# A row tensor laid out with 36 KB from row to row in place of 32 KB

## The chip, the cores and the metric

The kernel runs on the 8 NeuronCores of one Trainium2 chip, as two dies of four cores each. The metric is the device time of the slowest core, in microseconds (us): 841.88 us as the median of 3 runs (841.67 to 842.82). All numbers are float32.

## The reference

```python
deg = adj.sum(axis=1)                    # adj: 8192 x 8192
dis = (deg + 1e-8) ** -0.5
a_norm = dis[:, None] * adj * dis[None, :]
h = a_norm @ x                           # x: 8192 x 256
y = x + (h @ W.T + b)                    # W: 256 x 256
out = (y - mean(y)) / sqrt(var(y) + 1e-5)    # over the 256 features
```

Each output row needs one row of the matrix, but scaled by the degrees (row sums) of all 8192 nodes.

## The kernel before, in words

**Who does what.** Each core makes 1024 output rows. It loads its own 1024 matrix rows transposed, as 64 panels of 128 x 1024 ("columns"), which go into the matrix product. The degrees of the 7168 nodes of the other cores it computes itself: it also loads those 7168 rows, as 56 row panels (`FAR`) of 128 rows x 8192 numbers, and only sums them. Nothing passes between cores. So a core's input is about 235 MB of rows, and some 42 MB of columns with the matching 128 x 256 blocks of x beside them: 36 MB in the far transfers and 5 MB in the two of its own panels.

**The row transfers.** A row of 8192 float32 is 32 KB. `rows` in HBM holds [56 panels, 128 partitions, row]. SyncE (SP) loads a panel in two halves (`CHUNKS = 2`): a chunk is 128 partitions x 4096 numbers, so one run of 16 KB from each of 128 rows, 2048 KB in all. The last panel is cut into five pieces (16, 8, 4, 2 and 2 KB a row, `LAST_WIDTHS`). That makes 115 row transfers (line 218). They go round a ring of four slots (`row_ring`, `SLOTS = 4`): before chunk n is issued, SP waits until ScalarE (line 216) and VectorE (line 217) have summed chunk n - 4.

**The column transfers.** ScalarE issues them on its own queue, four far panels at a time: `far_colx` holds for each partition 4 x (1024 + 256) numbers, 20 KB in one run, and the runs of the 128 partitions lie one behind another. There are 14 of these transfers, the last issued at 700.6 us, after which rows alone are loaded. The panels of its own come first, as two transfers of the same form on SP's queue.

**What is done with a chunk.** ScalarE sums the left half of it (line 303, a copy with an accumulator), VectorE the right half (line 361). The parts give the degree (VectorE, line 367), GpSimd takes it to the power -0.5 (line 246), ScalarE scales the block of x with it (line 313), and TensorE multiplies the 128 x 1024 panel with the scaled block into PSUM (line 434). So panel j of the product waits for both chunks of rows j. GpSimd adds up the columns of its own rows (line 242) for the own degrees.

**The end.** The last three panels take another way: x of these is multiplied with W early on, and when the last degree is there, only 16 short matmuls (line 481) are left, then the layer norm's statistics (line 397), the normalising (lines 340 and 414) and four output transfers (line 224).

**The order** is written out by hand, engine by engine; nothing is planned by a tool. The change touches the declaration of `rows` (line 88) and the host's preparation of it (line 506); line 218, which reads it, stays as it is:

```python
sp.dma_start(row_ring[:, n % SLOTS, 0:columns.stop - columns.start],
             rows[j, :, half * CHUNK + columns.start:half * CHUNK + columns.stop])
```

Of the kernel before, what the change touches and what calls it, by code (L numbers as in the profile page):

```python
# [25 lines left out]
F32 = mybir.dt.float32  # L26
# [4 lines left out]
P = 128  # L31
N = 8192
# [4 lines left out]
FAR = N // P - OWN  # L37
# [5 lines left out]

CHUNKS = 2
CHUNK = N // CHUNKS


LAST_WIDTHS = (CHUNK, CHUNK // 2, CHUNK // 4, CHUNK // 8, CHUNK // 8)
SLOTS = 4
# [17 lines left out]
def chunks_of(j):  # L67

    widths = LAST_WIDTHS if j == FAR - 1 else (CHUNK,) * CHUNKS
    starts = [sum(widths[:c]) for c in range(len(widths))]  # L70
    return [(j * CHUNKS + c, start // CHUNK, slice(start % CHUNK, start % CHUNK + width))
            for c, (start, width) in enumerate(zip(starts, widths))]
# [12 lines left out]
def build_program():  # L85
    nc = bass.Bass("TRN2", target_bir_lowering=False)

    rows = nc.dram_tensor("rows", [FAR, P, N], F32, kind="ExternalInput").ap()
    own_colx = nc.dram_tensor("own_colx", [OWN_LOADS, P, OWN // OWN_LOADS, COLX], F32, kind="ExternalInput").ap()
    far_colx = nc.dram_tensor("far_colx", [FAR // TOGETHER, P, TOGETHER * COLX], F32, kind="ExternalInput").ap()  # L90
    tail_xt = nc.dram_tensor("tail_xt", [P, TAIL, HALVES, P], F32, kind="ExternalInput").ap()
# [5 lines left out]
    with ctx:  # L97
        def sb(name, shape):
            return ctx.enter_context(nc.sbuf_tensor(name, shape, F32))
# [3 lines left out]

        row_ring = sb("row_ring", [P, SLOTS, CHUNK])
        col_ring = sb("col_ring", [P, COL_SLOTS, TOGETHER * COLX])
# [103 lines left out]
        def _(sp):  # L209
# [3 lines left out]
            for j in range(FAR):  # L213
                for n, half, columns in chunks_of(j):
                    if n >= SLOTS:
                        sp.wait_ge(act_summed, n - SLOTS + 1)
                        sp.wait_ge(dve_summed, n - SLOTS + 1)  # L217
                    sp.dma_start(row_ring[:, n % SLOTS, 0:columns.stop - columns.start], rows[j, :, half * CHUNK + columns.start:half * CHUNK + columns.stop])\
                        .then_inc(rows_in[n % SLOTS], 16)
# [299 lines left out]
```

## Time and profile before

| | before |
|---|---|
| median of 3 runs | 841.88 us |
| profiled execution, its own time | 842.57 us |
| its span (first to last instruction, slowest core) | 841.0 us |
| spans of the 8 cores | 837.7 to 841.0 us |
| instructions on a core | 3045 |
| busy: TensorE / VectorE / ScalarE / GpSimd | 369.5 / 279.8 / 256.2 / 193.6 us |
| bytes moved by a core's DMA engines | 278.48 MB |
| mean rate over the span | 331 GB/s |

The profile is of one execution. PE is TensorE (PEld its weight loads), DVE VectorE, ACT ScalarE, POOL GpSimd, SP SyncE; a q behind a name is the engine's queue of instructions. q1 is the DMA queue that SP issues to, q10 that of ScalarE. In the strips the span is cut into 40 equal slices of 21 us. MB are 10^6 bytes in the profile; KB are 1024 bytes. Rows of the trace that carry the argument follow further down, in numbered groups.

### The profile page before, as it was taken

The page shows a single profiled execution, that of the slowest core. Times are in us where ns is not written, and L with a number is a line of the kernel's source. Part 1 is how long each engine was busy: PE and PEld are TensorE (multiplying, and loading weights), DVE is VectorE, ACT ScalarE, POOL GpSimd, SP SyncE. Part 2 cuts the span into 40 slices and gives each one's busy share as a digit, 9 for nine tenths or more (in the row PEclk, how much of TensorE's full clock was granted, in tenths as well). Part 3 has the DMA queues.
Part 4 walks back from the last instruction along what each step waited for, and adds up shares of the span by engine and source line. Part 5 has one row for each costly group of instructions (what it writes and reads, how often), then busy time and mean ns, then how long its engine had stood idle before and what let it go on. Part 6 is the DMA issues. An engine that isn't in the chain of part 4 may idle for free.

```text
span 841.0 us, 3045 instructions; the slowest of 8 cores (837.7 to 841.0 us)
## 1 busy us (share of the span) xinstructions
PE 369.5 (44%) x612; PEld 158.2 (19%) x612; DVE 279.8 (33%) x195; ACT 256.2 (30%) x307; POOL 193.6 (23%) x136
## 2 busy tenths in 40 slices
PE   0205253342534352524326334526344354359876
PEld 0102121111211121201112111102111121124355
DVE  0233342332432423423333323233233333334344
ACT  0112332332332423423323323233233233353344
POOL 0874211221121212112211212121112121350001
PEclk9956666665765766675866767666666576679977
DMA  8999999999999999999999999999999999999993
GB/s 258 332 330 332 327 337 340 337 338 334 339 340 339 340 337 339 343 337 344 337 323 342 342 339 343 342 341 338 338 338 342 345 339 340 342 338 344 342 335 131
DMA packets 19892, 278.48 MB, mean 331 GB/s; under 512 B 2208, under 2 KB 2336, under 8 KB 3488
## 3 DMA queue, kind: packets, MB, share of 16 engines
q1 hardware_dynamic: 17424, 241.18, 84.9%
q10 hardware_dynamic: 2448, 37.09, 13.1%
q14 instruction: 15, 0.12, 0.0%
q8 instruction: 5, 0.08, 0.0%
HBM read 277.22 MB, written 1.05 MB: 331 GB/s over the span
## 4 chain that ended last, share of the span: by engine, by line
DMA 88%; DVE 8%; another core or an unknown queue 1%; issue 1%; PE 0%; POOL 0%; SPq 0%; ACT 0%; POOLq 0%; DVEq 0%; ACTq 0%
DMA row_ring<-rows 88%; DVE sums L361 8%; PE ps L481 0%; DVE res_mean L379 0%; POOL rstd L277 0%; POOLq L97 0%; SPq L212 0%; ACT row_ring L303 0%; DVE res_mean L381 0%; DVEq L360 0%; POOL dis L246 0%; SPq L217 0%; ACT res L340 0%; DVE stats L397 0%
## 5 line engine op out<-in xcount | busy, mean ns | idle before, releaser
L434 PE MATMUL ps<-col_ring 128*128 128x512 f32 x424 | 311.2, 902 | 428.2 <-ACT col_ring L313 428.2
L361 DVE TENSOR_REDUCE sums<-row_ring 128x1 f32<-128x2048 f32 (+2 forms) x115 | 256.4, 2230 | 510.2 <-DMA row_ring<-rows 510.1
L303 ACT ACTIVATE row_ring<-row_ring 128x2048 f32<-128x2048 f32 (+2 forms) x115 | 214.5, 1865 | 541.2 <-DMA row_ring<-rows 541.0
L434 PEld LDWEIGHTS ps<-col_ring 128*128 128x128 f32 x424 | 120.5, 299 | 617.5 <-issue 617.5
L246 POOL TENSOR_TENSOR dis<-deg,minus_half 128x1 f32<-128x1 f32 x56 | 32.7, 584 | 608.5 <-DVE deg L367 608.5
L242 POOL TENSOR_TENSOR col_sum<-col_sum,col_ring 128x1024 f32<-128x1024 f32 x56 | 131.0, 2339 | 5.4 <-DMA col_ring<-far_colx 4.6
L434 PE MATMUL ps<-own 128*128 128x512 f32 x64 | 27.6, 592 | 0.0
L313 ACT ACTIVATE col_ring<-col_ring,dis 128x256 f32<-128x256 f32 x53 | 26.1, 493 | 3.8 <-POOL dis L246 3.8
L303 ACT ACTIVATION_READ_ACCUMULATOR row_ring<-row_ring 128x1 f32 x115 | 21.4, 186 | 0.0
L444 PE MATMUL ps<-wt_sb,xt_sb 128*128 128x256 f32 x12 | 4.4, 542 | 34.7 <-DVE wt_sb L352 34.7
L434 PEld LDWEIGHTS ps<-own 128*128 128x128 f32 x64 | 12.2, 190 | 15.3 <-issue 15.3
L255 POOL TENSOR_TENSOR col_sum<-col_sum,own 128x1024 f32<-128x1024 f32 x6 | 14.6, 2431 | 0.9
L481 PE MATMUL ps<-tail_y,col_ring 128*128 128x256 f32 x48 | 13.3, 440 | 0.8 <-ACT tail_y L313 0.6
L348 DVE TENSOR_REDUCE wt_mean<-wt_sb 128x2 f32<-128x512 f32 x1 | 0.7, 686 | 31.6 <-DMA xt_sb<-tail_xt 31.6
L481 PEld LDWEIGHTS ps<-tail_y,col_ring 128*128 128x128 f32 x48 | 10.5, 222 | 3.5 <-issue 1.7
L367 DVE TENSOR_REDUCE deg<-sums 128x1 f32<-128x5 f32 (+1 forms) x56 | 8.9, 158 | 6.2 <-DVE sums L361 0.5
L303 ACT ACT_TABLE_LOAD x1 | 1.3, 1283 | 31.4 <-DMA row_ring<-rows 31.4
L444 PEld LDWEIGHTS ps<-wt_sb,xt_sb 128*128 128x128 f32 x12 | 3.3, 288 | 35.3 <-issue 34.6
L469 PE MATMUL ps<-wt_sb,h_t 128*128 128x256 f32 x32 | 7.6, 398 | 1.9 <-DVE h_t L375 1.9
L251 POOL TENSOR_TENSOR col_sum<-own 128x1024 f32<-128x1024 f32 x1 | 2.3, 2337 | 21.9 <-DMA own<-own_colx 21.9
L469 PEld LDWEIGHTS ps<-wt_sb,h_t 128*128 128x128 f32 x32 | 6.3, 198 | 3.6 <-issue 2.7
L258 POOL TENSOR_TENSOR res<-own,bias_sb 128x2048 f32<-128x2048 f32 x1 | 4.5, 4500 | 0.0
(37 smaller groups left out, 46.0 us busy)
## 6 DMA issues: line engine op xcount, KB each, us to landing
row_ring<-rows SPq DMA_DIRECT2D x111, 2048.0 KB, 24.6
col_ring<-far_colx ACTq DMA_DIRECT2D x13, 2560.0 KB, 19.1
own<-own_colx SPq DMA_DIRECT2D x2, 2560.0 KB, 18.3
col_ring<-far_colx ACTq DMA_DIRECT2D x1, 2176.0 KB, 17.4
row_ring<-rows SPq DMA_DIRECT2D x1, 1024.0 KB, 17.8
out<-res SPq DMA_DIRECT2D x4, 256.0 KB, 2.6
row_ring<-rows SPq DMA_DIRECT2D x1, 512.0 KB, 13.0
row_ring<-rows SPq DMA_DIRECT2D x2, 256.0 KB, 5.1
```

The costliest lines, as they stand in the source:

```text
L242: pool.tensor_tensor(col_sum[:, :], col_sum[:, :], col(j), ALU.add).then_inc(col_sum_done, 1)
L246: pool.tensor_tensor(dis[:, OWN + j:OWN + j + 1], deg[:, OWN + j:OWN + j + 1], minus_half[:, 0:1], ALU.pow).then_inc(dis_done, 1)
L255: pool.tensor_tensor(col_sum[:, :], col_sum[:, :], own[:, t, 0:OWN_ROWS], ALU.add)\
L258: pool.tensor_tensor(res[:, :, :], own[:, :, OWN_ROWS:COLX], bias_sb[:, None, :].to_broadcast([P, OWN, D]), ALU.add).then_inc(residual_don ...
L303: act.activation(part, part, ACT.Copy, accum_out=sums[:, j, 1 + 2 * c:2 + 2 * c])\
L313: act.activation(scaled, scaled, ACT.Copy, scale=dis[:, OWN + j:OWN + j + 1]).then_inc(x_scaled, 1)
L361: dve.tensor_reduce(sums[:, j, 2 + 2 * c:3 + 2 * c], row_ring[:, n % SLOTS, width // 2:width], AX_X, ALU.add).then_inc(dve_summed, 1)
L367: dve.tensor_reduce(deg[:, OWN + j:OWN + j + 1], sums[:, j, 0:1 + 2 * len(chunks_of(j))], AX_X, ALU.add).then_inc(deg_done, 1)
L434: ins = pe.matmul(h_ps(h, i), x[:, h * P:(h + 1) * P], columns[:, i * BANK:(i + 1) * BANK], start=first, stop=last)
L444: ins = pe.matmul(xw_ps[:, k, :], xt_sb[:, k, h, :], wt_sb[:, h, :], start=h == 0, stop=h == HALVES - 1)
L469: pe.matmul(out_ps[t], h_t[:, h, t * P:(t + 1) * P], wt_sb[:, h, :], start=h == 0, stop=False)
L481: ins = pe.matmul(out_ps[t], col(MAIN + k)[:, t * P:(t + 1) * P], tail_y[:, k, :], start=False, stop=k == TAIL - 1)
```

## The change

`rows` is declared with 9216 numbers to a row in place of 8192: each row of 32 KB has 4 KB behind it that no transfer reads. The host pads the array with zeros. The slices that line 218 takes are the same, so the same 16 KB runs are loaded into the same places; only the distance between the starts of the 128 runs of a transfer becomes 36 KB in place of 32 KB, and a panel takes 4.5 MB of HBM in place of 4 (MB of 1024 KB). The other tensors stay.

```diff
 CHUNKS = 2
 CHUNK = N // CHUNKS
+PITCH = N + 1024
...
-    rows = nc.dram_tensor("rows", [FAR, P, N], F32, kind="ExternalInput").ap()
+    rows = nc.dram_tensor("rows", [FAR, P, PITCH], F32, kind="ExternalInput").ap()
...
-            "rows": np.ascontiguousarray(far_rows),
+            "rows": np.pad(far_rows, ((0, 0), (0, 0), (0, PITCH - N))),
```

## Rows read from the trace of the kernel before

**Rows 1.** The cores: span and mean granted clock of TensorE, and each die's median.
```profile
core 0: 838.6 us, clock 0.700
...
core 2: 837.7 us, clock 0.716
...
core 7: 841.0 us, clock 0.703
```

**Rows 2.** The page of core 7: DMA strips, all packets, and packets, MB, engine share by queue.
```profile
DMA  8999999999999999999999999999999999999993
GB/s 258 332 330 332 327 337 340 337 338 334 339 340 339 340 337 339 343 337 344 337 323 342 342 339 343 342 341 338 338 338 342 345 339 340 342 338 344 342 335 131
DMA packets 19892, 278.48 MB, mean 331 GB/s; under 512 B 2208, under 2 KB 2336, under 8 KB 3488
...
q1 hardware_dynamic: 17424, 241.18, 84.9%
q10 hardware_dynamic: 2448, 37.09, 13.1%
```

**Rows 3.** The chain of work that ended last, by line, core 7.
```profile
DMA row_ring<-rows 88%; DVE sums L361 8%; PE ps L481 0%; DVE res_mean L379 0%; POOL rstd L277 0%; POOLq L97 0%; SPq L212 0%; ACT row_ring L303 0%; DVE res_mean L381 0%; DVEq L360 0%; POOL dis L246 0%; SPq L217 0%; ACT res L340 0%; DVE stats L397 0%
```

**Rows 4.** Groups of instructions: busy us, mean ns, idle us before them and its releaser.
```profile
L434 PE MATMUL ps<-col_ring 128*128 128x512 f32 x424 | 311.2, 902 | 428.2 <-ACT col_ring L313 428.2
L361 DVE TENSOR_REDUCE sums<-row_ring 128x1 f32<-128x2048 f32 (+2 forms) x115 | 256.4, 2230 | 510.2 <-DMA row_ring<-rows 510.1
L303 ACT ACTIVATE row_ring<-row_ring 128x2048 f32<-128x2048 f32 (+2 forms) x115 | 214.5, 1865 | 541.2 <-DMA row_ring<-rows 541.0
...
L246 POOL TENSOR_TENSOR dis<-deg,minus_half 128x1 f32<-128x1 f32 x56 | 32.7, 584 | 608.5 <-DVE deg L367 608.5
```

**Rows 5.** The timeline of core 7's end: start us, duration us, instruction.
```profile
828.41 0.42 ACT L303 ACTIVATE row_ring<-row_ring 128x256 f32<-128x256 f32 x1 [0.26 <-DMA row_ring<-rows]
828.42 0.42 DVE L361 TENSOR_REDUCE sums<-row_ring 128x1 f32<-128x256 f32 x1 [0.35 <-DMA row_ring<-rows]
...
836.63 1.81 SPq L224 DMA_DIRECT2D out<-res  x4
```

**Rows 6.** DMA issues: KB of each, and median us from issue to landing.
```profile
row_ring<-rows SPq DMA_DIRECT2D x111, 2048.0 KB, 24.6
...
row_ring<-rows SPq DMA_DIRECT2D x1, 1024.0 KB, 17.8
...
row_ring<-rows SPq DMA_DIRECT2D x1, 512.0 KB, 13.0
row_ring<-rows SPq DMA_DIRECT2D x2, 256.0 KB, 5.1
```

**Rows 7.** SP: ns of an issue (minimum/median/maximum), and its wait for slots.
```profile
L218 SPq DMA_DIRECT2D row_ring<-rows x115: 327/328/1670, 2.0 to 825.6; - x115
...
SPq L216 <- ACT row_ring L303: 736.1, 111, 29.5
```

**Rows 8.** The DMA view of core 7 from 100 to 700 us.
```profile
DMA packets 13599, 203.27 MB, mean 339 GB/s; under 512 B 1508, under 2 KB 1508, under 8 KB 1508
...
q1 hardware_dynamic: 12146, 176.92, 87.1%
q10 hardware_dynamic: 1440, 26.22, 12.9%
```

**Rows 9.** The DMA view of core 7 from 760 to 800 us.
```profile
DMA packets 938, 13.66 MB, mean 342 GB/s; under 512 B 104, under 2 KB 104, under 8 KB 104
...
q1 hardware_dynamic: 937, 13.65, 100.4%
```

**Rows 10.** The DMA view of core 7 from 20 to 60 us.
```profile
DMA packets 1006, 13.22 MB, mean 330 GB/s; under 512 B 128, under 2 KB 168, under 8 KB 296
...
q10 hardware_dynamic: 488, 5.68, 42.9%
```

**Rows 11.** The rate strip of core 2, the slice of 349 third from the end.
```profile
GB/s 268 334 333 331 336 336 335 344 340 334 341 343 334 340 341 336 343 343 338 342 338 341 342 343 341 343 336 339 343 340 342 340 342 337 340 343 336 349 330 137
```

**Rows 12.** Core 7 from 60 to 100 us: busy by engine, clock, DMA share, GB/s.
```profile
60.00:100.00 40.00, 16.81 (x22) 6.76 (x23) 14.24 (x9) 11.48 (x14) 15.21 (x8) 0.59 1.01 332
```

## The prediction

> **What bounds the kernel now.** I read the cores first [rows 1]. All eight end within 3.3 us of each other (837.7 to 841.0), so the slowest, core 7, can stand for the rest, and a gain must come to every core to count. Its two strips of 40 slices come next [rows 2]: the 16 DMA engines are at nine tenths or more from the second slice to the last but one, while the core takes in 323 to 345 GB/s. The chain of waits says the same from the other side [rows 3]: 88% of the span is the transfer of a row chunk, 8% the sum of a chunk on VectorE, which lies on the chain only because a ring slot must be summed before it is loaded again. The groups of instructions show how far the engines are from being the limit [rows 4]: VectorE sat 510.1 us and ScalarE 541.0 us waiting for row chunks to land, and TensorE's 311.2 us of far matmuls followed 428.2 us of idling for the scaling that a landed row releases. So the time is bytes divided by the rate at which HBM and the DMA engines hand them over.
>
> The end of the program is a short serial tail: the last chunk's two sums start at 828.41 and 828.42, the first output transfer is issued at 836.63, and the span ends at 841.0 [rows 5]. That is some 12.6 us in which no input moves, and the change doesn't touch it.
>
> **The change, part by part.** It alters no engine's instructions. The 115 row transfers (111 of 2048 KB, one of 1024, one of 512, two of 256) [rows 6] keep their destination, their byte counts, their waits and their place in SP's queue. What moves is the distance in HBM between the starts of the runs of one transfer, from 32 KB to 36 KB. Three parts have to be priced.
>
> First, issuing. A row issue takes SP 328 ns at the median [rows 7], and SP issues 115, or 37.7 us of an 841 us span, in turn waiting 736.1 us for ScalarE to free a slot [rows 7]. Before and after, the source is 128 equal runs at one fixed step, so neither the number of packets nor the issue should differ: q1 moved 17424 packets [rows 2], and I expect exactly these. Cost 0. Even 100 ns more on each issue would hide: with four slots a transfer lands 24.6 us after its issue at the median [rows 6], while a slot's worth of data moves in 2.10 MB / 339 GB/s = 6.2 us, so about four transfers stand in the queue and the engines have work during an issue.
>
> Second, bytes. The added 4 KB per row is unread. The bytes stay 56 rows x 128 x 32 KB = 234.88 MB in the row transfers, of 278.48 MB in all [rows 2]. Cost 0.
>
> Third, the rate of the row transfers, the only term that can move. At 339 GB/s, the mean of 100 to 700 us [rows 8], these 234.88 MB take 692.9 us, so each per cent of their rate is worth 6.9 us. No row shows a 36 KB step, so I bound it by the other layouts that the trace does show:
>
> - The column transfers have runs of 20 KB lying one behind another (a step of 20 KB, so they start at multiples of 4 KB, as the padded rows will). By shares of the 16 engines per MB, q1, nearly all rows, costs 84.9% / 241.18 MB = 0.352% per MB and q10, nearly all columns, costs 13.1% / 37.09 MB = 0.353% [rows 2]. Two layouts without anything in common come out equal within 0.3%. In 100 to 700 us alone it is 87.1 / 176.92 = 0.492 and 12.9 / 26.22 = 0.492 [rows 8]: the same again.
> - By stretches, rows alone (760 to 800 us, q10 absent) ran at 342 GB/s [rows 9], the 13% column mix at 339 [rows 8], and 20 to 60 us, where q10 holds 42.9% of the engines, at 330 [rows 10]. So the 32 KB step is found in the fastest stretch, not in the slowest. Part of the 330 belongs to the small constants (296 of its 1006 packets under 8 KB [rows 10]), so it isn't clean evidence against 4 KB multiples.
> - The upper end of the rate that any row shows over a slice of 21 us is 349 GB/s, on core 2 [rows 11]. Were the rows at 349 in place of 339, they would take 673.0 us, 19.9 less.
> - The lower end: taking all of the 330 against 342 to be the price of the column layout, its own rate would be about 342 - 12 / 0.429 = 314 GB/s, and rows at that rate would take 748.0 us, 55 more. The milder reading, rows at the mixed 330, is 711.8 us, 18.9 more.
>
> The value I take is no change of rate, because the row nearest to the question, the per-byte comparison of two layouts in one stretch of 600 us, gives no difference. The ends -19.9 and +18.9 go into the range; +55 is kept as the far end outside it.
>
> The sum is made for the profiled execution, 842.57 us, which is the 841.0 us span and 1.6 us around it, and lies 0.7 us above the median of the three runs, 841.88. Issue 0, bytes 0, rate 0: 842.6 for that execution, and less 0.7 on the scale of the median 841.9 us.
>
> A sentence of the Trainium skill bears on how much can be gained at all: HBM Reference, Specifications, gives about 358 GB/s as a core's share of its stack with both cores of a pair streaming. An estimate from that page: with rows at 358 they would take 656.1 us, 36.8 less, and the trace's steady 339 is 95% of that share, so little is lost to any cause.
>
> **Rival 1: the 32 KB step does cost, and the padding frees it (faster).** The 16 DMA engines of a core walk through runs whose starts differ by multiples of a power of two. If such runs queue up at the same part of the memory, a step of 36 KB spreads them. For it: the rate wavers between 323 and 345 from slice to slice [rows 2] while the engines stay busy, so packets are slowed by something shared, and a single slice reached 349 [rows 11]. Against it: the columns with their other step gain nothing per byte [rows 2, 8], and rows alone are the fastest stretch [rows 9]; though in a mix the rows' queueing may hold back the columns too, so this is not proof. Half of the way to 349 gives 344 GB/s, 682.8 us, 10.1 less: 831.8 us. All of it is 822.0.
>
> The Trainium skill has this as a rule (DMA: Bandwidth & Descriptors, Latency and other measured facts, on HBM row pitch): copies with a row pitch of 512 KiB ran at 207 GB/s where a pitch padded by 4 KB gave 214, and larger powers of two lost far more. An estimate from that page, with its whole 3.3% given to the rows: 22.7 us less, 819.2; its smallest pitch is 16 times this kernel's, and no row here shows the effect.
>
> **Rival 2: runs at 4 KB phases are worse (slower).** If the tensor itself starts on one, each 16 KB run now starts at a multiple of 16 KB and is one aligned block. With the padding three of four runs straddle a boundary of 16 KB and touch two blocks where they touched one; the theory is that the memory pays for each block touched. It decides from the first row transfer on, in all 115. For it: the stretches with more column traffic, whose runs also start at multiples of 4 KB, are the slower ones, 330 and 332 against 342 [rows 8, 9, 10, 12]. Against it: the per-byte equality [rows 2, 8]. Price: half of the way to 330, 334.5 GB/s, is 702.2 us, 9.3 more: 851.2 us; all of it is 860.8.
>
> **Rival 3: the change reaches no DMA (same).** If the transfer were cut otherwise for the new step, the packets would show it. Cut in half, q1 would show some 14,000 more of them. I hold this at 1 in 100 and count it with the forecast.
>
> Were the rows faster, nothing else is late next: with 10.1 us less, VectorE still has some 500 us of waits for rows and ScalarE 530 [rows 4], and the pool's column adds have 608.5 us of waits beside them [rows 4]. So a gain in rate arrives whole, and so does a loss.
>
> **How the numbers follow.** No change of rate 0.39 (rival 3 within), faster by rival 1 0.34, slower by rival 2 0.27. A measurement of this kernel tells 0.2%, 1.7 us, from no change, which is a quarter of a per cent of the rows' rate; the forecast's own case is 840.2 to 843.6. In rival 1 I expect anything down to 822 and in rival 2 anything up to 861, the small effects likelier than the large. Leaving about one in ten at either side, the range is 826 to 856 us.
>
> **What would show it.** Right: q1 with 17424 packets again, 100 to 700 us at 339 GB/s within one, and the equality of the two queues per MB kept. Rival 1: above 341 in that stretch, above 344 in 760 to 800 us, and a median landing below 24.6 us. Rival 2: below 337, and q1's share per MB above q10's. The forecast is wrong if the span moves by over 1.7 us with the tail of 12.6 us unchanged; it is wrong in its reasoning if the span stays but both the rate and the tail moved.

## The result, and the profile after

| | before | after |
|---|---|---|
| median us, 31 runs each | 841.22 | 843.15 |
| lowest to highest | 838.48 to 844.55 | 840.4 to 848.6 |
| profiled execution, its own time | 842.57 | 841.81 |
| its span, slowest core | 841.0 | 840.3 |

The ratio after to before is 1.0023, 95% interval 1.0012 to 1.0033: 1.9 us slower, at the edge of what this kernel's measurement tells from no change. A program on all eight cores runs in one of two states, and every ratio here compares runs in the faster one, where all runs but two of the 2 MB kernel were. The profiled execution of after is the shorter of the two, so the profile can't show where those 1.9 us are. What it can show is whether the layout changed the flow of the data.

The page of the changed kernel (slowest core, 6): busy shares and rates in 40 slices, all packets, and the two queues with packets, MB and share of the 16 engines.

```profile
DMA  9999999999999999999999999999999999999992
GB/s 273 332 334 333 337 338 333 340 338 338 338 340 340 340 340 345 337 344 338 338 334 343 340 339 344 337 340 345 341 342 342 344 340 334 346 335 342 340 330 102
DMA packets 19892, 278.48 MB, mean 331 GB/s; under 512 B 2208, under 2 KB 2336, under 8 KB 3488
...
q1 hardware_dynamic: 17424, 241.18, 84.6%
q10 hardware_dynamic: 2448, 37.09, 12.8%
```

Against [rows 2]: the packets and bytes of both queues are the same to the last one, the mean is 331 GB/s as before, and the slices between the first and the last waver from 330 to 346, where they wavered from 323 to 345. The chain of waits, by line, is again 88% row transfers [rows 3]:

```profile
DMA row_ring<-rows 88%; DVE sums L362 7%; PE ps L482 1%; DVE res_mean L380 0%; POOLq L98 0%; POOL rstd L278 0%; SPq L213 0%; DVEq L361 0%; ACT row_ring L304 0%; ACT res L341 0%; SPq L218 0%; DVE stats L398 0%; SPq L219 0%; ACT tail_y L314 0%
```

The steady stretch, 100 to 700 us, that answers to [rows 8], and behind it SP's issues of rows, with their ns (minimum, median, maximum), that answer to [rows 7]:

```profile
DMA packets 13646, 203.89 MB, mean 340 GB/s; under 512 B 1517, under 2 KB 1517, under 8 KB 1517
...
q1 hardware_dynamic: 12193, 177.54, 87.0%
q10 hardware_dynamic: 1440, 26.22, 12.5%
```

```profile
L219 SPq DMA_DIRECT2D row_ring<-rows x115: 327/328/682, 2.0 to 823.8; - x115
```

340 GB/s in place of 339, and 328 ns an issue as before. One core can differ from another by as much as the effect, so I took all eight. In this stretch the cores of before ran at 339 or 340, those of after at 338 to 340. The trace also holds the moment at which each transfer landed: over the eight cores, the last row landing came at 826.1 us on average before and 826.0 after, and from there to the end of the span it was 12.9 and 12.8 us.

On core 6 alone the end looks longer than in [rows 5]: the last sum starts at 826.56 and the span ends at 840.3, 13.7 us in place of 12.6.

```profile
825.43 8.49 PE L482 MATMUL ps<-tail_y,col_ring 128*128 128x256 f32 x29
826.56 0.42 DVE L362 TENSOR_REDUCE sums<-row_ring 128x1 f32<-128x256 f32 x1 [0.29 <-DMA row_ring<-rows]
...
831.01 0.43 DVE L398 BATCH_NORM_STATS2 stats<-ps 128x6 f32<-128x256 f32 x1 [2.46 <-PE ps L482]
```

In this timeline (start us, duration, instruction) the rows of the last two panels landed close together, so TensorE was still at the last panel but one when the last degree was ready, and the statistics waited 2.46 us for it, where the wait on the core of [rows 5] was 1.04 us. That is how data happens to arrive in one execution, not a price of the layout: the mean over the cores didn't move.

### The profile page after: what moved, and what is told of

Its sections match the earlier page's. It is cut to its first block, busy times and chain, and to the rows that moved or that the text cites. A ratio compares the mean times of both kernels' runs of the same rounds, so it can differ in the third digit from the quotient of the medians.

```text
span 840.3 us, 3045 instructions; the slowest of 8 cores (837.1 to 840.3 us)
## 1 busy us (share of the span) xinstructions
PE 362.2 (43%) x612; PEld 157.0 (19%) x612; DVE 279.1 (33%) x195; ACT 256.2 (30%) x307; POOL 193.7 (23%) x136
## 3 DMA queue, kind: packets, MB, share of 16 engines
q1 hardware_dynamic: 17424, 241.18, 84.6%
q10 hardware_dynamic: 2448, 37.09, 12.8%
## 4 chain that ended last, share of the span: by engine, by line
DMA 88%; DVE 8%; another core or an unknown queue 1%; PE 1%; issue 1%; SPq 0%; ACT 0%; POOLq 0%; POOL 0%; DVEq 0%; ACTq 0%
DMA row_ring<-rows 88%; DVE sums L362 7%; PE ps L482 1%; DVE res_mean L380 0%; POOLq L98 0%; POOL rstd L278 0%; SPq L213 0%; DVEq L361 0%; ACT row_ring L304 0%; ACT res L341 0%; SPq L218 0%; DVE stats L398 0%; SPq L219 0%; ACT tail_y L314 0%
## 5 line engine op out<-in xcount | busy, mean ns | idle before, releaser
L435 PE MATMUL ps<-col_ring 128*128 128x512 f32 x424 | 304.2, 884 | 432.6 <-ACT col_ring L314 432.6
```

The source lines that it names most:

```text
L435: ins = pe.matmul(h_ps(h, i), x[:, h * P:(h + 1) * P], columns[:, i * BANK:(i + 1) * BANK], start=first, stop=last)
```

## The experiments

Each run was timed against the kernel before on the same chip, in four groups (the forecast's and three more), and the last three ran on three different chips. In the four groups before took 841.2, 830.5, 841.1 and 828.1 us. So only ratios are compared between groups.

**The 36 KB layout again, and its two sizes taken apart.** The change gives 36 KB steps and moves three of four runs off a multiple of 16 KB, counted from the array's first byte (where in HBM that byte lies is not known). Two edits separate these: a start 4 KB later with the old step, and a step of 48 KB with the old phase.

> The changed kernel once more, 36 KB from row to row, as the yardstick of this group. Three theories. Phase: runs that start at multiples of 4 KB instead of 16 KB cost the 0.23% seen, so about +1.9 us. Step: the longer step costs, some 0.5 us per KB of step, so +1.9 us as well. Nothing: the layout doesn't matter and the 0.23% is drift between groups of runs, so within 0.1% of before. A ratio of 1.001 to 1.004 keeps the first two.

Measured: 830.08 against 830.53 us, ratio 0.9994 (0.9983 to 1.0005). No slowdown on this chip.

```diff
-    rows = nc.dram_tensor("rows", [FAR, P, N], F32, kind="ExternalInput").ap()
+    rows_flat = nc.dram_tensor("rows", [FAR * P * N + 1024], F32, kind="ExternalInput").ap()
+    rows = rows_flat[1024:1024 + FAR * P * N].rearrange("(j p n) -> j p n", p=P, n=N)
```

> The rows stay 32 KB apart, but the whole tensor is read from 4 KB behind its start, so each 16 KB run starts 4 KB later than before. Phase theory: each run straddles a 16 KB boundary, +1.9 us or up to a third more (all runs straddle, where with 36 KB three of four did): +1.9 to +2.6. Step theory: 0. Nothing: 0.

Measured: 834.65 us, 1.0049 (1.0035 to 1.0063), +4.1 us. This is more than the phase theory gave, while the 36 KB layout beside it lost nothing.

```diff
+    rows = nc.dram_tensor("rows", [FAR, P, N + 4096], F32, kind="ExternalInput").ap()
```

> 48 KB from row to row: the step grows four times as much as in the change, and every run starts at a multiple of 16 KB as before. Phase theory: 0. Step theory at 0.5 us per KB: +7.7 us, ratio 1.009. Nothing: 0.

Measured: 829.77 us, 0.9994 (0.9984 to 1.0004). The step theory expected 1.009 and falls.

```diff
+    rows = nc.dram_tensor("rows", [FAR, CHUNKS, P, CHUNK], F32, kind="ExternalInput").ap()
...
-rows[j, :, half * CHUNK + columns.start:half * CHUNK + columns.stop]
+rows[j, half, :, columns.start:columns.stop]
```

> The rows are stored by chunks, so a transfer reads one unbroken block of 2 MB, 16 KB from run to run. Phase theory: 0. Step theory: -7.7 us, ratio 0.991. Nothing: 0. If the scattered layout of both kernels cost what separates the rows-only rate of 342 GB/s from the single best slice of 349, about -14 us.

Measured: 835.19 us, 1.0054 (1.0041 to 1.0068), slower, +4.7 us. All four expectations missed. An unbroken block of 2 MB to a transfer isn't the best form of it.

**Where the offset run loses.** Its rate between 100 and 700 us is 344 or 345 GB/s on every core where the 36 KB run had 343 to 345, so the flow isn't slower. By 800 us a core had taken in 273.6 MB of its 277.5 on average with the offset and 273.4 with the 36 KB layout (summed over the packets of the eight cores). These are both kernels' rates in 40 slices of 1 us from 788 to 828 us, the digits above them the share of time in which the DMA engines are busy. First the 36 KB layout, slowest core:

```profile
DMA  9989989997999999899997432450000000001995
GB/s 344 377 319 344 360 344 344 377 360 279 377 360 344 360 328 319 270 344 311 307 295 268 168 125 86 104 195 0 0 0 0 0 8 0 0 8 53 383 383 229
```

Then the 4 KB offset:

```profile
DMA  9899999998999997998168310171003600000000
GB/s 410 311 311 328 393 311 328 344 344 311 336 377 328 311 410 279 311 360 377 82 131 352 139 61 37 53 242 41 25 25 68 225 2 0 0 0 8 0 0 8
```

The first keeps most engines busy until 809 us and has its last rows in by 815. The second drops to one tenth at 807, picks up for a piece and dribbles on until 820 us: most engines have nothing left, and a few still have old work. The trace gives for each transfer the 16 moments at which its DMA engines landed. Between the first and the last of the 16 there are, on average over the transfers 21 to 105 and the eight cores, 7.3 us before the change, 6.0 after it, 5.4 in the 36 KB run of this group and 11.1 with the offset. It is two engines that lag and not all. With the offset 14 of the 16 have landed 3.6 us after the first, the fifteenth comes at 7.1 and the last at 11.1; in the 36 KB run these are 4.2, 4.6 and 5.4 us.

The ring of four slots (24.8 us from issue to landing at the median) hides such a lag as long as the others have a next transfer. At the end the transfers are short and soon there is none. Before the last small piece is issued, SP waits until the chunk four before it is summed, and that needs all 16 landings. Of this chunk 14 parts were there at 804.7 us and the last at 814.0, so the last piece was issued at 816.5; with 36 KB the times were 807.7, 809.0 and 811.5 (means over the cores). So the last row landed at 819.1 us against 814.2.

The dense layout is another case. Its landings are 8.0 us apart, but without a jump at the last two, and by 800 us it was 0.7 MB behind the 36 KB run, some 2 us at 344 GB/s. Its last row landed at 818.5 us, 4.3 later, so about half of the loss lies in the flow and half in the end. What makes it so is open.

**Is it the offset, or where the array lies?**

```diff
+    rows_flat = nc.dram_tensor("rows", [FAR * P * N + 1024], F32, kind="ExternalInput").ap()
+    rows = rows_flat[0:FAR * P * N].rearrange("(j p n) -> j p n", p=P, n=N)
```

> The same tensor size as in the run with the offset (one flat array, 4 KB longer than the rows), but the 4 KB lie behind the last row and the reading starts at the first byte, so every run's place is that of the kernel before. The offset run was 0.49% slower (+4.1 us), with the 16 DMA engines of a transfer landing some 11 us apart where before they were 7. If the 4 KB start did that: 0 here. If it was the other size or declaration (the array put elsewhere in HBM): +4 us again.

Measured: 840.54 against 841.11 us, 1.0002 (0.999 to 1.0013), landings 6.3 us apart. So the other size and declaration cost nothing, and the 4 KB start did it. The offset itself wasn't run on this chip, but its repeat below is on a third chip.

**Does any step cost?** Nothing so far had shown that a step can matter at all. For the next three, each partition's rows of several panels stand one behind another: 64 panels in the first (shown), the same with 1024 unread numbers behind them in the second, 16 panels in the third.

```diff
+    rows_all = nc.dram_tensor("rows", [1, P, 64 * N], F32, kind="ExternalInput").ap()
...
+rows_all[j // 64, :, j % 64 * N + half * CHUNK + columns.start:j % 64 * N + half * CHUNK + columns.stop]
```

> The rows are stored by partition: partition p holds its row of panel 0, 1, 2 ... one behind another, in 64 places of which 56 are used, so the 128 runs of a transfer lie 2 MB apart. Theory that the layout hardly matters: within 0.5%, 826 to 835 us. Theory that a step of a large power of two makes the runs queue at one part of HBM (the Trainium skill, DMA: Bandwidth & Descriptors, Latency and other measured facts, 164 GB/s at 2 MB against 214): an estimate from that page is 693 us x (214 / 164 - 1) = +211 us for the rows, over 1000 us.

> As with 2 MB from run to run, with 4 KB of padding behind each partition's 64 places, so the step is 2 MB and 4 KB. If 2 MB is slow by the runs' queueing and padding spreads them: back to 828 to 835 us. If 2 MB is slow for its mere distance: as slow as the 2 MB run. If neither is slow: both within 0.5% of before.

> The same with groups of 16 panels: 512 KB from run to run. Theory that layout hardly matters: 826 to 835 us. Power-of-two theory: between, an estimate from the same page (207 GB/s against 214) is 3.3% of the rows' time or +23 us, 853 us.

Measured, against 841.11 us: 2 MB 1616.98 us, 1.9203 (1.9148 to 1.9258); 2 MB and 4 KB 867.05 us, 1.0316 (1.0299 to 1.0334); 512 KB 887.89 us, 1.0544 (1.0519 to 1.057). The first result is far over the estimate that was made for it, over 1000 us. The stretch from 100 to 700 us of the 2 MB kernel:

```profile
DMA packets 6971, 104.18 MB, mean 174 GB/s; under 512 B 783, under 2 KB 783, under 8 KB 783
...
q1 hardware_dynamic: 6181, 90.02, 94.0%
q10 hardware_dynamic: 785, 14.11, 5.9%
```

of the 512 KB kernel:

```profile
DMA packets 12905, 193.08 MB, mean 322 GB/s; under 512 B 1436, under 2 KB 1436, under 8 KB 1436
...
q1 hardware_dynamic: 11454, 166.76, 87.2%
q10 hardware_dynamic: 1440, 26.22, 12.3%
```

and of the one with 2 MB and 4 KB:

```profile
DMA packets 13281, 198.67 MB, mean 331 GB/s; under 512 B 1471, under 2 KB 1471, under 8 KB 1471
...
q1 hardware_dynamic: 11829, 172.33, 86.9%
q10 hardware_dynamic: 1440, 26.22, 12.6%
```

At 2 MB the engines are busy all the time, and the rows' packets take 2.5 times as long per byte as the columns'. What tells it is the share per MB: rows 94.0 / 90.02 = 1.044, columns 5.9 / 14.11 = 0.418 in the same stretch. At 512 KB it is 0.523 against 0.469, at 2 MB and 4 KB 0.504 against 0.481. The columns, whose layout stayed, aren't dragged along. These layouts also change which addresses successive transfers read, but the kernel with 2 MB and 4 KB has the same order and gets most of the loss back, so it is the step that does it. For 512 KB no padded run was made.

The last kernel's remaining 3.2% is mostly a lower rate: 331 GB/s where the run with the 4 KB behind, on the same chip, had 337 to 341. By 800 us it was 7.2 MB behind that run, some 21 us of the 26.6 by which its last row landed later. The rest falls at the end; its landings are 11.2 us apart, but they thin out gradually over the last four engines (6.5, 7.6, 9.1 and 11.2 us after the first) and don't jump as with the offset.

The Trainium skill (DMA: Bandwidth & Descriptors, Latency and other measured facts, on HBM row pitch) has copies between HBM tensors slower at row pitches of a large power of two, 207 GB/s at 512 KiB and 164 at 2 MiB, and at the full 214 again when 4 KB pad a pitch of 4 MiB. These runs agree in kind, but not in the sizes. An estimate from that page gives 23 us at 512 KB and 211 us at 2 MB; measured were 47 and 776 us. After padding the 2 MB step by 4 KB, 3.2% stayed. That the runs queue up at one part of HBM is not shown by any run; what is shown is that the exact step, and not the mere distance, makes the loss.

**Where it begins, and the repeats.** The last group ran the 36 KB layout and the 4 KB offset again, an offset of 16 KB, and a step of 128 KB (groups of four panels).

> The changed kernel a third time. So far 1.0023 (1.0012 to 1.0033) and, on another chip, 0.9994 (0.9983 to 1.0005). Theory that it is a small real cost of the layout: 1.001 to 1.003 again. Theory that it belongs to the chip or to where a program's arrays happen to lie: anything from 0.998 to 1.003, and no rate between 100 and 700 us that differs by over 1 GB/s.

> 32 KB from row to row, all read 4 KB later, once more. If a common 4 KB start has a price of its own: 1.004 to 1.006 again, with the 16 engines' landings of one transfer about 11 us apart and the one latest engine some 9 us behind the middle one. If the first was chance of that chip: within 0.1% and 5 to 8 us apart.

> The same with a start 16 KB later, so each run is on a multiple of 16 KB relative to the array again. If the 4 KB phase is what costs: 0, landings 5 to 8 us apart. If any shifted start costs (for instance because the array is otherwise well placed): +4 us.

> Groups of four panels stored by partition: 128 KB from run to run. 512 KB cost 5.4%, 2 MB 92%, 32 KB nothing that padding gives back. If the queueing sets in gradually with each doubling: 1 to 2.5% slower, 850 to 862 us on a chip where before takes 841. If it sets in only above some step: within 0.3%. The split of the DMA engines' time between the queues per MB tells it too: rows above columns by the loss of the rows.

| layout | median us | ratio to before, 828.09 us | first to last landing, us |
|---|---|---|---|
| 36 KB again | 828.55 | 1.0003 (0.9992 to 1.0014) | 5.7 |
| 4 KB offset again | 831.83 | 1.0046 (1.0030 to 1.0062) | 10.4 |
| 16 KB offset | 826.17 | 0.9982 (0.9970 to 0.9994) | 5.4 |
| step of 128 KB | 826.44 | 0.9984 (0.9972 to 0.9995) | 4.6 |

The offset's cost came again in size and in kind (14 engines by 4.2 us after the first, then 7.7 and 10.4; last row at 816.0 us against 812.9 with 36 KB). These are the rates in 40 slices of its repeat, the last two being 301 and 85 GB/s where the 36 KB run of the group has 340 and 106:

```profile
GB/s 262 350 337 343 340 346 348 346 349 346 346 349 331 349 348 347 346 346 347 345 341 342 350 344 349 346 342 347 339 335 347 340 346 346 345 350 347 346 301 85
```

The slices before those are in the same band as in the other kernels. The 16 KB offset shows that a shift as such is harmless. The step of 128 KB misses the expected gradual loss: here the loss sets in between 128 and 512 KB, and a step of 32 KB is four times below. The two gains of 0.16 and 0.18% have intervals clear of 1, but each stands on one group, and the ratio of the 36 KB layout moved by 0.29% from one group to another; I don't claim a better kernel from them.

## Why the prediction was right, and where not

**The value and the range.** 841.9 us was forecast as no change. The medians were 843.15 us in the first group, 1.9 us slower than its before, and 0.06% faster and 0.03% slower in the two later ones. The 1.9 us of the first group are a little over the 1.7 us that the prediction named as telling from no change, while the span of the profiled execution moved by 0.7 us the other way. The range 826 to 856 was far wider than was needed. Of its two sides neither mechanism in the form that was priced took place.

**Issue and bytes at nothing.** The page after has 17424 packets, 241.18 MB and 328 ns an issue, so the transfers aren't cut otherwise, as rival 3 would have it. That a declared step does reach the DMA is shown by the 2 MB run.

**The rate stays.** Shown: 340 GB/s on the page's core where 339 within one was named, 343 from 760 to 800 us where 342 was before, a last landing that moved by 0.1 us over eight cores.

**The comparison per MB.** It was the right view and was read too finely. I called the two layouts equal within 0.3%, but 12.9% is rounded to 0.1, which alone is 0.4%. On core 2 of the same execution of before it was 87.3 / 177.56 = 0.492 against 12.6 / 26.22 = 0.481, so 2% between the queues is within the scatter from core to core: worked out from the packets, rows over columns per MB goes from 0.99 to 1.02 over the eight cores of before. The equality within 0.3% on which the value was chosen was the luck of one core. The sign that I named for rival 2, rows dearer than columns per MB, duly appeared after the change (0.490 against 0.477) and meant nothing. What the view can tell was shown by the 512 KB step: 11% between the queues at a loss of 5.4%, about twice the loss.

**Rival 1, the old step costs.** I left it a door open: that rows which queue could slow the columns in the mix as well and so hide in an equal share. The 2 MB run closes it, 1.044 against 0.418. But the price of rival 1, -10.1 us, is 1.5% of the rows' rate, which by the 512 KB run would show as some 3% between the queues, and that is about as much as the cores scatter. So one core's trace could not exclude it; the measured runs of 36, 48 and 128 KB did. The price rested on a single slice of 349 GB/s. Slices of 349 and more are common in the runs of the two chips on which the same kernel is 1.3 and 1.6% faster; a lone slice is no reserve that a layout could free.

**Rival 2, runs that straddle 16 KB.** The mechanism had a true core and the wrong carrier. A 4 KB phase does cost, +4.1 and +3.7 us, when all runs share it. It isn't paid block by block in the rate, from which I took +9.3 us: the rate was 345 GB/s. It is paid once, at the end, as the lag of two engines. With 36 KB the phases 0, 4, 8 and 12 KB are spread over the partitions, the landings are no further apart than before (6.0, 5.4 and 5.7 us against 7.3), and nothing is paid. That the even spread is the reason is only argued, and one run speaks against it as the whole reason: with 2 MB and 4 KB the phases are spread in the same way, and its landings are 11.2 us apart. No run tried other mixtures, nor a common start of 8 or 12 KB.

**The tail.** That a change of rate would arrive whole rested on waits of 500 us and more on the engines, and stands. (The 608.5 us of [rows 4] are GpSimd's waits for a degree before line 246, not waits of the column adds.) But the step assumed that the tail after the last landing, 12.6 us, is all that the end costs. The stretch in which the 16 engines run dry is part of it, and it is what the layout can move.

**Open.** Why the first group of 31 runs found 1.0023 and two later groups of 12 found 0.9994 and 1.0003. No profile shows a difference that large, and the chips differ. Also open is which two of the 16 engines lag under a common 4 KB start, whether they are always the same, and why: the landings carry no engine's number.

## What to carry to other kernels

A step of 32 KB between the runs of a transfer cost nothing that padding by 4 KB could give back, and 48 and 128 KB cost nothing either; 512 KB cost 5.4% and 2 MB 92%, so look at the step first where it is a large power of two. To see from a profile whether a layout is slow, divide each queue's share of the DMA engines by its MB in one stretch where both run, and take differences of less than a few per cent, or those seen on one core alone, for scatter. When a load-bound kernel gets slower at an unchanged rate, look at how the DMA share falls at the end of the load: here two lagging engines cost nothing until there was no next transfer.

## What was not expected of the hardware

- A transfer's 16 DMA engines do not land together: 4.6 to 7.3 us apart in the good layouts of a 2 MB transfer that takes about 24 us from issue to landing, and 10.4 to 11.1 us when every run starts 4 KB later, where two of the 16 come 3 to 7 us behind the other fourteen.
- An unbroken 2 MB block to each transfer was 0.54% slower than runs of 16 KB at 32 KB steps.
- At a step of 2 MB the 16 engines read 174 GB/s with their busy share at nine tenths throughout; here the busy share alone told nothing of the slow layout.
- The same kernel took 828.1 and 841.1 us on different chips, a difference of 1.6% that is larger than every effect of the small steps.
